# Reordering the hand-over from routing to the expert blocks, the padding writes and SyncE's row addresses in a fused conv + mixture-of-experts kernel

**Trace summary.** One profiled execution on the slowest core, in us unless ns is written; L12 is line 12 of the kernel. 1 busy time (PEld: TensorE's weight loads), 2 busy tenths in 40 slices (PEclk: granted clock), 3 DMA queues, 4 the chain that ended last, 5 costly groups with the idle time before them and its releaser, 6 DMA issues.

```text
span 373.3 us, 9254 instructions
## 1 busy us (share of the span) xinstructions
PE 297.5 (80%) x2300; PEld 265.6 (71%) x2300; DVE 228.1 (61%) x950; ACT 171.6 (46%) x462; POOL 176.6 (47%) x251
## 2 busy tenths in 40 slices
PE   0999689999999999999999986576787978796000
PEld 0353579999999999999999975465576767685000
DVE  4898267989998999998989754511112221223086
ACT  1254545654564565565465434123334434345064
POOL 3010021554654565465465444357567777777400
PEclk9999899999999999999999997859999999999555
DMA  8858512222222222222222271266676767772296
GB/s 252 244 176 323 227 47 72 94 101 99 98 98 97 99 105 97 97 100 96 93 104 103 86 225 59 58 205 186 212 229 209 219 209 235 220 253 76 73 347 255
DMA packets 37385, 57.66 MB, mean 154 GB/s; under 512 B 6540, under 2 KB 23567, under 8 KB 37232
## 3 DMA queue, kind: packets, MB, share of 16 engines
q1 hardware_dynamic: 30320, 47.98, 38.2%
q0 software_dynamic: 4544, 8.44, 7.1%
q10 hardware_dynamic: 2496, 0.96, 1.1%
HBM read 30.49 MB, written 14.97 MB: 122 GB/s over the span
## 4 chain that ended last, share of the span: by engine, by line
PE 48%; SPq 16%; DMA 14%; issue 9%; DVE 8%; ACT 2%; POOL 1%; POOLq 1%; ACTq 0%; DVEq 0%
PE bank L1337 14%; PE bank L1347 13%; PE bank L1305 6%; DMA xwin<-lines 6%; SPq L465 6%; PE bank L1285 5%; SPq L474 3%; SPq L480 3%; DMA w_blk<-w_all 3%; PE bank L1401 3%; DMA wide<-result 3%; PE bank L1410 2%; DMA woff_sb<-in_w_offset 2%; PE bank L1273 1%; SPq L402 1%
## 5 line engine op out<-in xcount | busy, mean ns | idle before, releaser
L586 POOL DMA_INDIRECT routed<-payload,slot x64 | 63.0, 985 | 88.4 <-DVE slot L978 70.7
L638 POOL DMA_INDIRECT result<-y,to x78 | 76.7, 983 | 35.1 <-DVE to L1223 16.8
L1337 PE MATMUL bank<-S,xwin 100*128 100x144 f32 x512 | 77.1, 295 | 1.7 <-DMA xwin<-lines 0.8
L1347 PE MATMUL bank<-filt_sb,samp 128*128 128x128 f32 x576 | 73.3, 276 | 0.1
L1347 PEld LDWEIGHTS bank<-filt_sb,samp 128*128 128x128 f32 x576 | 69.7, 193 | 0.3 <-ACT samp L726 0.2
L1337 PEld LDWEIGHTS bank<-S,xwin 100*128 100x128 f32 x512 | 67.2, 192 | 3.3 <-issue 2.9
L726 ACT ACTIVATE samp<-bank 128x432 f32<-128x432 f32 (+1 forms) x96 | 45.5, 483 | 44.7 <-PE bank L1337 42.3
L1231 DVE TENSOR_TENSOR y<-bank,w_blk 128x256 f32<-128x256 f32 x39 | 16.5, 424 | 80.8 <-PE bank L1410 79.4
L1401 PE MATMUL bank<-rowsT,w_blk 128*128 128x256 f32 x156 | 45.7, 419 | 19.6 <-DMA w_blk<-w_all 17.7
L1401 PEld LDWEIGHTS bank<-rowsT,w_blk 128*128 128x128 f32 x156 | 28.4, 203 | 26.0 <-issue 14.8
L744 ACT ACTIVATE rowsT<-bank 128x256 f32<-128x256 f32 x39 | 14.9, 383 | 69.5 <-PE bank L1390 69.5
(11 more groups left out here) (115 smaller groups left out, 353.4 us busy)
## 6 DMA issues: line engine op xcount, KB each, us to landing
w_blk<-w_all SPq DMA_DIRECT2D x39, 321.0 KB, 2.7
xwin<-lines SPq DMA_DIRECT2D x64, 120.0 KB
xwin<-lines SPq DMA_DIRECT2D x32, 160.0 KB
rows_in<-routed SPq DMA_DIRECT2D x39, 129.0 KB, 2.6
wide<-result SPq DMA_DIRECT2D x8, 512.0 KB, 5.6
w_all<-in_experts SPq DMA_DIRECT2D x4, 642.0 KB, 10.9
x<-in_x_tiles SPq DMA_DIRECT2D x1, 2048.0 KB, 11.4
out_tiles<-res SPq DMA_DIRECT2D x8, 256.0 KB, 3.6
```

The lines of the kernel that those rows point to most:

```text
L586: nc.gpsimd.indirect_dma_start(routed, bass.IndirectOffsetOnAxis(slot[:, par, c2:c2 + 1], 0), payload[:, par, c2, :], None).then_inc((s.sc ...
L638: nc.gpsimd.indirect_dma_start(result, bass.IndirectOffsetOnAxis(to[:, slot, j:j + 1].bitcast(U32), 0), y[:, slot, j, :], None, bounds_che ...
L1337: last = nc.tensor.matmul(bank[5 + (par + g) % 2][:, i * TAPS * TT:(i + 1) * TAPS * TT], xwin[:, par, t, :], weights[:, t], start=True, st ...
L1347: last = nc.tensor.matmul(bank[7][:, 0:C], samp[:, par, j, :], filt_sb[:, j, :], start=(j == 0), stop=(j == TAPS - 1))
```

**Starting point.**

- median of 3 runs: 377.62 us (374.86 to 380.19)
- the profiled execution: 375.21 us, span 373.3 us
- busy share of the span: TensorE 80%, VectorE 61%, ScalarE 46%, GpSimd 47%
- chain of waits: TensorE 48%, SyncE's queue 16%, DMA 14%, issue 9%, VectorE 8%

**Reference program.**

```python
def _L0_ffn_ref(x, gate_w, gate_b, W1, b1, W2, b2):
    ...
    logits = xf @ gate_w + gate_b
    probs = jax.nn.softmax(logits, axis=-1)
    top2_vals, top2_idx = jax.lax.top_k(probs, 2)
    cw = jnp.zeros((N, Ee), dtype=xf.dtype).at[jnp.arange(N)[:, None], top2_idx].add(top2_vals)
    def step(acc, params):
        w1, bb1, w2, bb2, we = params
        h = jax.nn.gelu(xf @ w1 + bb1, approximate=False)
        y = h @ w2 + bb2
        return (acc + we[:, None] * y, None)
    ...
x = x + _L0_conv_ref(_ln_c(x), L0_conv_w_offset, L0_conv_b_offset, L0_conv_filt)
t = _to_tokens(x)
t = t + _L0_ffn_ref(_ln_t(t), L0_ffn_gate_w, L0_ffn_gate_b, L0_ffn_W1, L0_ffn_b1, L0_ffn_W2, L0_ffn_b2)
```

**Patch.** VectorE copies the destinations of blocks 0 and 1 before the routing of the last band, runs the last links of the first plan one band earlier, and finishes blocks 0 and 1, and copies the destinations of block 2, before the second plan rather than after it. TensorE orders the first two blocks and the last band's gate and counts anew. ScalarE loads its Gelu table before the last band's evacuation, and writes all eight paddings, one after each of the blocks 4 to 11; before, it wrote four after blocks 2 and 3, and SyncE the other four among the blocks 4 to 11. SyncE reads row addresses for up to four blocks in one group of register loads, instead of two.

```diff
...
 W_UP = HID + HALVES
 WROW = W_UP + HALVES * C + C
 RING = 4
-SP_PADS = EXPERTS // 2
+LOOK = 4
 GB = 4
 BACK = 4
 
...
         TURNS = BLOCKS // RING
         REST = BLOCKS - TURNS * RING
 
-        def block_loop(eng, step, first=0):
+        def block_loop(eng, step, first=0, turns=None):
 
             for place in range(first, RING):
                 step(0, place)
-            with eng.Fori(1, TURNS) as turn:
-                for place in range(RING):
-                    step(turn, place)
+            for lo, hi in turns or ((1, TURNS),):
+                with eng.Fori(lo, hi) as turn:
+                    for place in range(RING):
+                        step(turn, place, *((lo,) if turns else ()))
             for place in range(REST):
                 step(TURNS, place)
 
...
                 sp.dma_start(rows_in[:, slot, :, :], routed[bass.ds(row, BLOCK), :].rearrange("(j p) w -> p j w", p=P)
                              ).then_inc(rows_arrived[slot], 16)
 
-            def load_blocks(turn, places, last_early=None, pad=None):
+            def load_blocks(turn, places, last_early=None):
 
                 rows = list(first_rows(turn, places[0], 1))
                 for at, place in enumerate(places):
                     if at + 1 == len(rows) and not is_last(turn, place):
                         if place == last_early:
                             everything_routed()
-                        rows += first_rows(turn, place + 1, 1 if place + 1 == last_early else min(2, len(places) - at))
+                        n = min(LOOK, len(places) - at) if last_early in (None, place) else last_early - place
+                        rows += first_rows(turn, place + 1, min(n, BLOCKS - 1 - turn * RING - place) if isinstance(turn, int) else n)
                     load_weights(turn, place, rows[at])
                     if not is_last(turn, place):
                         load_rows(turn, place + 1, rows[at + 1])
-                    if pad is not None and place % 2 == 0:
-                        write_padding(sp, pad + place // 2)
 
             def everything_routed():
 
...
             load_rows(0, 0, row)
             load_rows(0, 1, *first_rows(0, 1, 1))
             load_blocks(0, range(1, RING))
-            assert EARLY == 4 * RING and SP_PADS == 4 and TURNS % 2 == 1 and TURNS > 4
-            sp.wait_ge(s.pad_ready, 1)
+            assert EARLY == 4 * RING and TURNS % 2 == 1 and TURNS > 4
             with sp.Fori(1, 3) as turn:
-                load_blocks(turn, range(RING), pad=(turn - 1) * 2)
+                load_blocks(turn, range(RING))
             load_blocks(3, range(RING), last_early=RING - 1)
             with sp.Fori(2, TURNS // 2) as i:
                 load_blocks(i * 2, range(2 * RING))
...
                 act.wait_ge(s.rowsT_psum, i + 1)
                 at_least(act, s.h_psum, i - (RING - 1))
                 nc.scalar.activation(rowsT[:, slot, :], bank[slot][:, 0:BLOCK], ACT.Copy).then_inc(s.rowsT_ready, 1)
+
+            def warm_gelu():
+                act.wait_ge(s.warmed, 2)
+                nc.scalar.activation(warm[:, :], ones[:, :], ACT.Gelu).then_inc(s.warmed, 1)
 
             for u in range(3):
                 evacuate_S(0, 0, u)
...
                         std_band(b, par)
                         evacuate_tokens(b, par)
                 evacuate_rows(0, 0)
+                warm_gelu()
             with act.Else():
                 def step(b, par, _):
                     known = isinstance(b, int)
...
                 evacuate_tokens(BANDS - 2, 0)
                 evacuate_rows(0, 0)
                 std_band(BANDS - 1, 1)
+                warm_gelu()
                 evacuate_tokens(BANDS - 1, 1)
 
             def gelu(turn, place):
...
                     nc.scalar.activation(hid[:, slot, h, :], hidden_bank(slot)[:, h * BLOCK:(h + 1) * BLOCK], ACT.Gelu,
                                          bias=w_blk[:, slot, HID + h:HID + h + 1]).then_inc(s.h_ready, 1)
 
-            def block_step(turn, place):
+            def block_step(turn, place, lo=0):
                 if not is_last(turn, place):
                     evacuate_rows(turn, place + 1)
                 gelu(turn, place)
-                if isinstance(turn, int) and turn == 0 and place >= 2:
-                    act.wait_ge(s.pad_ready, 1)
-                    for e in range(SP_PADS + 2 * (place - 2), SP_PADS + 2 * (place - 1)):
-                        write_padding(act, e)
-
-            act.wait_ge(s.warmed, 2)
-            nc.scalar.activation(warm[:, :], ones[:, :], ACT.Gelu).then_inc(s.warmed, 1)
-            block_loop(act, block_step)
+                if lo == 1:
+                    if place == 0:
+                        act.wait_ge(s.pad_ready, 1)
+                    write_padding(act, (turn - 1) * RING + place)
+
+            PAD_TURNS = 1 + EXPERTS // RING
+
+            block_loop(act, block_step, turns=((1, PAD_TURNS), (PAD_TURNS, TURNS)))
 
 
             act.wait_ge(s.exp_in, 1)
...
                         dve.wait_ge((s.scat_even, s.scat_odd)[par],
                                     (b // 2) * 32 if isinstance(b, int) else (b - par) * 16)
                     nc.vector.tensor_copy(slot[:, par, :], slot_f[:, :]).then_inc(s.slot_ready, 1)
+
+            def keep_dest(turn, place):
+                i, slot, uses = block_at(turn, place)
+                dve.wait_ge(rows_arrived[slot], uses * 16 + 16)
+                if not isinstance(i, int):
+                    settle(dve)
+                at_least(dve, sent[slot], uses * (16 * SUBS))
+                if not isinstance(i, int):
+                    settle(dve)
+                nc.vector.tensor_copy(to[:, slot, :].unsqueeze(2), rows_in[:, slot, :, C:C + 1].bitcast(I32)
+                                      ).then_inc(s.to_ready, 1)
+
+            def finish(turn, place):
+                i, slot, uses = block_at(turn, place)
+                dve.wait_ge(s.y_psum2, i + 1)
+                at_least(dve, sent[slot], uses * (16 * SUBS))
+                b2_row = w_blk[:, slot, WROW - C:].unsqueeze(1).broadcast_to([P, SUBS, C])
+                nc.vector.tensor_tensor(y[:, slot, :, :], bank[slot][:, BLOCK:2 * BLOCK].rearrange(
+                    "p (j c) -> p j c", c=C), b2_row, ALU.add).then_inc(s.y_done, 1)
 
             def run(chain, b, par, links):
                 for link in links:
...
                     gathered_band(i * 2 + 1, 1)
                 for link in range(EARLY_LINKS):
                     plan_early(link)
+                keep_dest(0, 0)
+                keep_dest(0, 1)
             with dve.Else():
-                PLANNED = {EARLY_BANDS + 3: range(0, 5), EARLY_BANDS + 4: range(5, 10)}
+                PLANNED = {EARLY_BANDS + 3: range(0, 5), EARLY_BANDS + 4: range(5, 10), EARLY_BANDS + 5: range(10, EARLY_LINKS)}
 
                 def step(b, par, _):
 
...
                 run(choose, b - 1, 0, range(1, CHAIN))
                 normalise(b, 1)
                 run(place_rows, b - 1, 0, range(4))
+                keep_dest(0, 0)
+                keep_dest(0, 1)
                 run(choose, b, 1, range(CHAIN))
                 run(place_rows, b, 1, range(4))
-                for link in range(10, EARLY_LINKS):
-                    plan_early(link)
-
+
+
+            def block_step(turn, place):
+                finish(turn, place)
+                if not is_last(turn, place):
+                    keep_dest(turn, place + 1)
+
+            finish(0, 0)
+            finish(0, 1)
+            keep_dest(0, 2)
 
             m = [0]
 
...
                                     top_all[:, :, 0:1].broadcast_to([P, BANDS, EXPERTS]), ALU.subtract
                                     ).then_inc(s.exp_in, 1)
 
-            def keep_dest(turn, place):
-                i, slot, uses = block_at(turn, place)
-                dve.wait_ge(rows_arrived[slot], uses * 16 + 16)
-                if not isinstance(i, int):
-                    settle(dve)
-                at_least(dve, sent[slot], uses * (16 * SUBS))
-                if not isinstance(i, int):
-                    settle(dve)
-                nc.vector.tensor_copy(to[:, slot, :].unsqueeze(2), rows_in[:, slot, :, C:C + 1].bitcast(I32)
-                                      ).then_inc(s.to_ready, 1)
-
-            def finish(turn, place):
-                i, slot, uses = block_at(turn, place)
-                dve.wait_ge(s.y_psum2, i + 1)
-                at_least(dve, sent[slot], uses * (16 * SUBS))
-                b2_row = w_blk[:, slot, WROW - C:].unsqueeze(1).broadcast_to([P, SUBS, C])
-                nc.vector.tensor_tensor(y[:, slot, :, :], bank[slot][:, BLOCK:2 * BLOCK].rearrange(
-                    "p (j c) -> p j c", c=C), b2_row, ALU.add).then_inc(s.y_done, 1)
-
-            def block_step(turn, place):
-                finish(turn, place)
-                if not is_last(turn, place):
-                    keep_dest(turn, place + 1)
-
-            keep_dest(0, 0)
```

(16 more changed lines are left out.)

**After the run.** The edit saved 2.6% of the run time.

The changed kernel takes 367.14 us (median of 4 runs, 365.9 to 369.18) against 376.56 us for the kernel before in the same comparison (374.86 to 380.19). The ratio is 0.974, with a 95% interval of 0.969 to 0.979. The profiled executions took 367.47 us after and 375.21 us before; the spans are 365.6 and 373.3 us. The ratios in this document are estimated from each kernel's fast runs alone, while the times are medians of all its runs, so a ratio can differ a little from the quotient of the two times.

A forecast was written before the change was run, and what follows sets the result against it. GpSimd's sends bound the kernel from 300 us, SyncE's register loads and paddings before. At most 5 + 7.4 = 12.4 us, less about 4, leaves about 8.5: 377.6 - 8.5 = 369.1 us; predicted 369.0, between 364 and 374.5.

The forecast's parts named there:

- 5 us of earlier start: First send, at 241.14 us behind the second plan, should come near 236 us without that plan ahead of blocks 0 and 1.
- 7.4 us of removed waiting: Before 300 us, GpSimd's 40 sends took 58.9 us, 7.4 us over 1.287 us each; SyncE's loads and paddings paced them.
- less about 4 us: Deduction from the at most 12.4 us gain, for gaps at sends 1 to 3 and ScalarE's added work at blocks 4 to 11.
- gaps at sends 1 to 3: Early sends would still have gaps, as the second plan waits for block 1's down-projection; part of about 4 us.
- delays by ScalarE's paddings: Blocks 4 to 11: ScalarE's register loads and DMA issues between evacuations may hold blocks above 2.57 us each.
- nothing behind about block 12 goes faster than 1.287 us a send: From about block 12 on GpSimd's sends set the limit, so only the earlier start counts there.
- the change removes both causes: SyncE's pacing before 300 us: four of eight paddings leave it, and register-load groups fall from five to three per eight blocks.
- reading the addresses by four instead of two: On SyncE, eight blocks need three groups of loads instead of five; a group begins with up to 1.21 us.
- the second plan held the first finishes: Blocks 0 and 1 were finished at 239.83 us, behind the second plan; without it the first send comes near 236 us.
- The feared cost on ScalarE: Paddings delay each of eight blocks by over 1.5 us while ScalarE cannot evacuate: 12 us go, about 378 to 386 us.

**Why the prediction was right, and where its steps were not.**

The main cause: the expert blocks end 9.5 us earlier because the first send comes 5.05 us earlier and 4.4 us of GpSimd's waiting between sends go, and it takes two parts of the change together to do that. All positions are of one trace of each kernel and count from the last band's residual, the step before the expert blocks take over. The new order (destinations of blocks 0 and 1 copied early, the last band counted earlier, block 0 finished 5.9 us earlier) lets SyncE pass block 4's rows and read its registers while it would wait anyway, so that block 4's weights go out at 9.63 instead of 17.93 us. Moving the paddings, off SyncE and one by one on ScalarE, lets the blocks use that: SyncE no longer stands waiting for the counts that the paddings need, and on ScalarE no padding was seen to hold a block. With the new order alone the kernel took 375.7 us against 379.3 us (ratio 0.994); with the paddings off SyncE and the addresses read by four, but the old order, 376.2 us (0.995); with both, but the addresses read by two, the ratio was 0.974, that of the full change. At the last send the traces say 4.1 us for the order alone, 1.8 us for the other parts without it, and 9.5 us for all.

Of the two things about the paddings, their own work weighs more than the wait. With the paddings put back on both engines the last send came at 119.1 us, with SyncE's wait for the counts then moved behind its next fetches at 117.9 us, and in the changed kernel at 113.5 us, although block 4's weights already went out at 11.4 us with the wait moved. The ratios go the same way: 0.991, 0.989 and 0.974. Some of these sizes are TensorE's clock: over the first 10 us it was granted 0.61 to 0.69 in the three kernels with the new order and the old paddings, and 0.83 in the changed kernel, and block 0 was finished 0.9 to 1.7 us later before any padding was written.

- The time, 369.0 us forecast and 367.1 us measured, and the way were right. The sum was 5 us of earlier start and 7.4 us of removed waiting, less about 4 us. The earlier start measured 5.05 us. The waiting ahead of 300 us was 8.6 us and not 7.4, as the 40th send begins at 299.92 us and only 39 intervals of 1.287 us lie before it. Of the waiting, 4.4 us went: 4.9 us up to block 11, and 0.5 us came back behind it.
- That about 4 us had to be taken off was right in size by luck, not for the reasons given. The prediction expected gaps at sends 1 to 3, and they follow each other without any (from 11.20 to 18.96 us in the changed kernel, 2.6 us a block); it allowed for delays by ScalarE's paddings, and none shows. What waiting is left up to block 11, 3.6 us, lies ahead of the sends of blocks 7 and 11 (1.4 and 2.1 us), where TensorE waits for the weights of the block after (2.1 and 2.3 us) and SyncE has read addresses into registers just before it fetched them.
- That nothing behind about block 12 goes faster than 1.287 us a send was right, and in more kernels than two. From the send of block 11 to that of block 38 the eight traces took 69.6 to 70.4 us, and 54 sends at 1.287 us are 69.5 us. So every lead is won before block 11 and kept to the end.
- The step that failed is "the change removes both causes", as if the two terms could be added. Most of the waiting goes only together with the earlier start. With the order alone the first send came 4.6 us earlier, but from it to the send of block 11 the kernel took 37.7 us, against 36.9 us before; with the rest alone the first send came no earlier, and that stretch took 34.8 us; with both it took 31.9 us. With the paddings put back as before on SyncE and ScalarE the first send stayed early (12.2 us behind the residual, 16.3 before), but block 4's weights came 6.2 us after block 0's finish and the kernel took 376.1 against 379.3 us (ratio 0.991).
- Within it, reading the addresses by four instead of two was counted as a gain and was none. By two, the ratio is 0.974 as well, and that trace is 2.9 us shorter behind the residual. The interval of that run (0.958 to 0.989) is too wide to call by-four a loss. What the trace shows is 3.6 us of reading addresses directly ahead of a weight fetch, at block 8: two loads (0.29 and 1.81 us, the second for four addresses) and the register operations behind them, 0.15 us each.
- On this the Trainium skill, page "DMA: Bandwidth & Descriptors", section "Latency and other measured facts", gives a floor of about 600 ns for a `tensor_load`, and says that the compiler unrolls it four times by default to spread that cost. The trace does not bear out the floor: the 21 loads of the changed kernel took 0.27 to 1.81 us, with a median of 0.67 us. That larger groups help is not what these runs show, where the group stands on the path.
- That the second plan held the first finishes is what the trace of the kernel before shows: TensorE's products for block 0 end at 234.41 us (the row below), and its finish begins at 239.83 us. That the finishes must therefore go ahead of the plan is not borne out. With the finishes put back behind the second plan, and the rest of the order as changed, the first send came only 1.4 us later and the last send 0.5 us earlier. There the plan itself comes early: TensorE counts the last band 6.8 instead of 9.3 us behind the residual, the first plan's last links are out of the way by then, and the second plan ends 3.6 us earlier with the finishes right behind it. The times of that kernel (370.0 us, ratio 0.987, interval 0.980 to 0.993) leave open whether the finishes first are worth something that the one trace misses.

```profile
232.49 1.92 PE L1410 MATMUL bank<-w_blk,hid 128*128 128x128 f32 x8
```

- The feared cost on ScalarE, eight paddings between evacuations, did not appear. In the changed kernel, from 218 us on, the 60 us that ScalarE sat idle before copying transposed rows ended with TensorE, and the issue of a padding took 0.38 to 0.45 us of its queue. That fear was right for another layout: four paddings written in pairs on ScalarE delayed TensorE by 1.3 and 1.2 us when the weights came early (the paddings put back and SyncE's wait moved, 372.8 against 377.0 us).

This row of the changed kernel's waits is the one on ScalarE (what waited, for what: total, times, longest):

```profile
ACT rowsT L743 <- PE bank L1400: 60.0, 38, 4.7
```

What is not settled: how the order's gain divides between the early destinations, TensorE's order and the Gelu table, and the paddings' between SyncE and ScalarE, since these were not tried one by one; and what set TensorE's clock apart. On the Gelu table, the Trainium skill, page "ScalarE: Activation LUTs", section "What ACT_TABLE_LOAD costs", gives about 1,283 ns for a table load, and both traces agree (1.28 us); what moving it was worth, no run here shows.

**What to carry to other kernels.**

An engine that issues fetches in order is held by its first wait, so look at what stands ahead of the critical fetch in its queue: a wait that only a side job needs (here for the paddings' counts) with 3.6 us of register work behind it put the fetch 6 us late, while such work costs nothing where the engine waits anyway. Before adding up two gains, ask whether one can be used without the other: here 4.1 and 1.8 us apart were 9.5 us together, in one trace of each. And find the engine that sets the pace at the end (here GpSimd, 1.287 us a send), since only what makes it start earlier, or wait less before it is saturated, counts.

**What was not expected of the hardware.**

One load of addresses from SBUF into SyncE's registers took between 0.27 and 1.81 us, for one to four addresses, and a register operation behind it about 0.15 us. TensorE, nearly idle for the 2 us behind the residual, was granted 1.2 GHz for a part of the next 10 us in all eight traces, over a longer part in some than in others (0.61 to 0.83 of the full clock over those 10 us). The part of the kernel ahead of the last band's residual, which the edits hardly touch, ended between 224.75 and 234.19 us in eight traces. That spread is as large as the gain, so the single times of two kernels say less than positions counted from a point behind it.
